# A graph kernel's edge table laid out over 125 partitions in place of 128

### Which function is being tuned?

```python
x = _layernorm(x + L0(x, edge_index, edge_attr_16, ...))   # relu([x[dst], ea16] @ W1 + b1) @ W2 + b2, summed by src
x = _layernorm(x + L1(x, edge_index, ...))                 # attention, softmax over the edges of one src
x = _layernorm(x + L2(x, src, dst, edge_weight, ...))      # x[dst] * weight, summed by src, @ W
x = _layernorm(x + L3(x, edge_attr_32, ...))               # relu(x[src] + ea32), summed by dst, MLP
```

### What was edited?

The 25,000 edges are laid out as 125 partitions of 200. The loads of the edges' data, ScalarE's copies and the store to `attN` act on 125 partitions and are single DMAs; the gather of x still runs over 128 partitions, with the last three index rows zero, and is 200 calls. The store is cut in 8 pieces instead of 7. The tail memsets of VectorE go; GpSimd clears the index tile.

```diff
-ER = 196
-EL = EDGES - (P - 1) * ER
-EG = 7
+EP, ER = 125, 200
+EG = 8
...
-            sp.wait_ge(tails_set, 1)
-            natural(nat_dst, dst, ids_in)
             sp.wait_ge(keys_set, 1)
+            sp.dma_start(nat_dst[0:EP, :], dst.rearrange("(p r) -> p r", r=ER)).then_inc(ids_in, 16)
+            sp.wait_ge(keys_set, 2)
             flat_keys(flat_src, src, src_in)
             flat_keys(flat_dst, dst, dst_in)
-            sp.wait_ge(tails_set, 2)
-            natural(nat_w, ew, nat_in)
-            natural(nat16, ea16, nat_in)
-            natural(nat32, ea32, nat_in)
+            sp.dma_start(nat_w, ew.rearrange("(p r) -> p r", r=ER)).then_inc(nat_in, 16)
+            sp.dma_start(nat16, ea16.rearrange("(p r) w -> p (r w)", r=ER)).then_inc(nat_in, 16)
+            sp.dma_start(nat32, ea32.rearrange("(p r) w -> p (r w)", r=ER)).then_inc(nat_in, 16)
...
                 sp.dma_start(attN.rearrange("(p r) w -> p (r w)", r=ER)[:, i * ER8 * ATT:(i + 1) * ER8 * ATT],
-                             nat_att[:, i * ER8 * ATT:(i + 1) * ER8 * ATT]).then_inc(attn_out, 16)
+                             nat_att[0:EP, i * ER8 * ATT:(i + 1) * ER8 * ATT]).then_inc(attn_out, 16)
...
+            nc.gpsimd.memset(nat_dst, 0).then_inc(keys_set, 1)
             nc.gpsimd.memset(work[:, 3200:3712].bitcast(I32), int(PAD) - 1000).then_inc(keys_set, 1)
...
-            pool.wait_ge(ids_in, 32)
+            pool.wait_ge(ids_in, 16)
             for r in range(ER):
                 gather(nat_att[:, r * ATT + XD:r * ATT + XD + F], x, nat_dst, r, ax[r // ER8])
...
-            v.memset(nat_dst[P - F:P, EL:ER], 0).then_inc(tails_set, 1)
-            v.memset(nat_w[P - F:P, EL:ER], 0.0)
-            v.memset(nat16[P - F:P, EL * 16:ER * 16], 0.0)
-            link(v.memset(nat32[P - F:P, EL * F:ER * F], 0.0))
-            dve.sem_inc(tails_set, 1)
```

More of the change, by code:

```diff
@@ L162, in dram @@
             return nc.dram_tensor(name, shape, dt, kind="Internal").ap()
-        attN = dram("attN", (P * ER, ATT))
+        attN = dram("attN", (EDGES, ATT))
         attS = dram("attS", (ROWS, ATT))
@@ L194, in build @@
         work = sb("work", [P, 8 * W])
-        nat32, nat_w, nat_dst = big[:, 0:ER * F], big[:, J:J + ER], big[:, J + 256:J + 256 + ER].bitcast(I32)
+        nat32, nat_w, nat_dst = big[0:EP, 0:6400], big[0:EP, 6400:6600], big[:, 6600:6800].bitcast(I32)
         flat_src, flat_dst = (work[:, a:a + SC].bitcast(I32) for a in (3200, 3456))
@@ L198, in build @@
         nat_att = big[:, 4 * J - ER * ATT:4 * J]
-        nat16 = work[:, 0:ER * 16]
-        assert 4 * J - ER * ATT >= J + 512 and ER * 16 <= 3200 and 4224 + 2 * SC <= 7 * W
+        nat16 = work[0:EP, 0:3200]
+        assert 4 * J - ER * ATT >= 6800 and 4224 + 2 * SC <= 7 * W
         NS, NE, PF, QB = (sb(n, [P, J], U8) for n in ("not_start", "not_end", "first_seg", "last_seg"))
@@ L267, in build @@
         keys_set = sem("keys_set")
-        tails_set = sem("natural_tails_set")
         src_in, dst_in, ids_in = sem("src_in"), sem("dst_in"), sem("dst_ids_in")
@@ L678, in _ @@
             act.preload_act_table_set("natural_log_exp_and_others")
-            act.wait_ge(nat_in, 16 * 6)
-            rows = nat_att.rearrange("p (r w) -> p r w", w=ATT)
+            act.wait_ge(nat_in, 16 * 3)
+            rows = nat_att[0:EP, :].rearrange("p (r w) -> p r w", w=ATT)
             nc.scalar.activation(rows[:, :, A16:A16 + 16], nat16.rearrange("p (r w) -> p r w", w=16), ACT.Copy).then_inc(nat_rows, 1)
```

### What does the profiler show before the change?

The page is one execution under the profiler, slowest core; times in us unless marked ns, Lnnn a source line. Parts: engine busy times, 40 slices in busy tenths (PEclk is TensorE's granted clock), DMA queues, the critical chain, the costliest instruction groups (busy, mean ns, idle before and its releaser), DMA issues.

```text
span 2650.5 us, 13528 instructions
## 1 busy us (share of the span) xinstructions
PE 960.4 (36%) x3694; PEld 562.5 (21%) x3694; DVE 1243.2 (47%) x2401; ACT 514.0 (19%) x888; POOL 1473.3 (56%) x1457
## 2 busy tenths in 40 slices
PE   0100010110138666547556453526666636500000
PEld 0000000000024434312334332314444413300000
DVE  7700679778862633344642550267777662200000
ACT  0001000000013344100243231116656512200000
POOL 4777277777774472000472067520777077777777
PEclk9999999999999879767788686869888868855555
DMA  0115522220022112000112316312333100000000
GB/s 24 39 40 200 187 69 52 70 64 13 12 69 77 57 41 66 7 19 0 55 45 76 133 58 169 97 36 68 88 87 95 40 12 12 11 11 11 11 11 11
DMA packets 107127, 148.47 MB, mean 56 GB/s; under 512 B 54747, under 2 KB 74787, under 8 KB 102308
## 3 DMA queue, kind: packets, MB, share of 16 engines
q1 hardware_dynamic: 45842, 79.50, 8.8%
q0 software_dynamic: 46080, 34.22, 6.9%
q10 hardware_dynamic: 15120, 33.83, 3.6%
HBM read 80.55 MB, written 67.68 MB: 56 GB/s over the span
## 4 chain that ended last, share of the span: by engine, by line
DVE 23%; PE 22%; POOL 21%; issue 11%; SPq 9%; ACT 7%; DMA 6%; POOLq 0%; DVEq 0%; ACTq 0%
POOL out L565 15%; PE ps L865 10%; DVE rest L1303 5%; SPq L362 4%; DVE rest L1304 4%; POOL work L560 3%; DMA edge_rows<-attS 3%; SPq L380 3%; ACT big L703 3%; POOL upd L565 3%; DVE big L1599 2%; PE ps L931 2%; PE ps L928 2%; PE ps L936 2%; PE ps L977 2%
## 5 line engine op out<-in xcount | busy, mean ns | idle before, releaser
L560 POOL DMA_INDIRECT work<-table,from x132 | 147.5, 1118 | 493.9 <-SPq L501 454.5
L555 POOL DMA_INDIRECT big<-row,src_row x196 | 206.8, 1055 | 196.6 <-ACT work L653 113.0
L565 POOL DMA_INDIRECT out<-rest,src_end x196 | 203.1, 1036 | 127.0 <-DMA out<-big 64.9
L555 POOL DMA_INDIRECT big<-attN,edge_id x196 | 193.9, 989 | 101.8 <-issue 61.3
L555 POOL DMA_INDIRECT big<-in_x,src_id x196 | 200.1, 1021 | 62.6 <-issue 62.6
L555 POOL DMA_INDIRECT big<-in_x,big x196 | 186.5, 952 | 82.8 <-issue 59.5
L565 POOL DMA_INDIRECT out<-big,dst_end x196 | 193.0, 985 | 66.2 <-issue 64.7
L977 PE MATMUL ps<-ident,rest 128*128 128x128 f32 x160 | 50.3, 441 | 470.5 <-DVEq L1296 470.5
L1303 DVE TENSOR_TENSOR rest<-rest 128x128 f32<-128x128 f32 (+1 forms) x510 | 171.3, 336 | 17.6
L1304 DVE TENSOR_TENSOR rest<-rest 128x128 f32<-128x128 f32 (+1 forms) x510 | 166.1, 326 | 0.0
L1568 DVE SCALAR_TENSOR_TENSOR big<-ps,cols,work 128x896 f32<-128x896 f32 x42 | 48.3, 1151 | 216.4 <-ACT work L672 216.4
(11 more groups left out here) (315 smaller groups left out, 2510.4 us busy)
## 6 DMA issues: line engine op xcount, KB each, us to landing
edge_rows<-attS SPq DMA_DIRECT2D x21, 1134.0 KB
big<-in_x ACTq DMA_DIRECT2D x49, 256.0 KB, 3.0
out<-big ACTq DMA_DIRECT2D x49, 256.0 KB, 2.1
row<-work SPq DMA_DIRECT2D x7, 1344.0 KB
table<-work SPq DMA_DIRECT2D x21, 448.0 KB, 2.4
attN<-big SPq DMA_DIRECT2D x7, 1134.0 KB, 14.9
attS<-big ACTq DMA_DIRECT2D x7, 1134.0 KB, 4.3
work<-upd SPq DMA_DIRECT2D x14, 448.0 KB, 3.3
```

The source lines that it names most:

```text
L555: nc.gpsimd.indirect_dma_start(out=o, out_offset=None, in_=t, in_offset=bass.IndirectOffsetOnAxis(ap=index[:, m:m + 1], axis=0)).then_inc( ...
L560: nc.gpsimd.indirect_dma_start(out=o, out_offset=None, in_=t, in_offset=bass.IndirectOffsetOnAxis(ap=index[:, m:m + 1], axis=0), bounds_ch ...
L565: nc.gpsimd.indirect_dma_start(out=t, out_offset=bass.IndirectOffsetOnAxis(ap=index[:, m:m + 1], axis=0), in_=i, in_offset=None, bounds_ch ...
```

### How long did it take before?

| what | before |
|---|---|
| time, median of 3 runs | 2660.54 us (2659.81 to 2661.94) |
| the profiled execution: time, span | 2652.32 us, 2650.5 us |
| busy: PE, VectorE, ScalarE, GpSimd | 960.4, 1243.2, 514.0, 1473.3 us |
| chain by engine: VectorE, PE, GpSimd, SyncE's queue | 23%, 22%, 21%, 9% |

### Did it help?

Change in run time: -4.1%.

The time falls from 2660.3 to 2550.5 us (medians of 4 runs each, 2547.2 to 2553.5 after); the ratio is 0.9586, 95% interval 0.9569 to 0.9602. The profiled execution took 2547.2 us with a span of 2545.4 us, 105.1 us under the span before.

What follows compares the result with a forecast made beforehand. GpSimd's chain was taken to set the end: 41 us of its own gain plus the slack of 62 start the updates 103 us earlier, with later layers unchanged: 2660.5 - 103 = about 2557 us, range 2535 to 2590.

Steps and rivals of the forecast that it cites:

- Two chains run side by side, and GpSimd's has 62 us to spare: Until about 900 us, VectorE's sorts beside GpSimd's gathers: last gather ends at 832 us, first update starts at 894.6.
- The sorts come 120 to 155 us earlier, more than GpSimd can follow, so GpSimd sets the end: VectorE's sorts, with SyncE's queue free before the first ends: 120 to 155 us earlier, leaving GpSimd to set the end.
- GpSimd gains 41 us of its own: GpSimd's gathers before layer 0's updates: earlier start and shorter gap, less four more calls, gain 41 us.
- 20 at the start: GpSimd's first gather: starts some 20 us earlier, at about 8 us instead of 28.
- 5 for four calls: GpSimd's gathers: four more calls cost 5 us.
- 26 at the gap before the second gather: Between the last x gather and first `attN` gather: 41 us shrinks to about 15, as stores follow the gathers closely.
- The updates start 103 us earlier, and that reaches the end: Layer 0's updates: start 103 us earlier with the slack of 62 used up; layers behind unchanged, so about 2557 us.
- The strongest way to slower: 125 partitions crawl at 28 GB/s; `attN` store takes 175 us, second gather some 130 later: about 2730 us; slower 0.06.

### Why was the prediction right?

The change was forecast at 2557 us within 2535 to 2590, and took 2550.5 us. The mechanism was right; that the sum came so near is in part luck, as its terms missed by a few us each way.

The main cause of the gain is the partition count of the loads of the edges' own data, above all of the two attribute loads. Over 127 partitions they crawled at about 28 GB/s and held SyncE's queue for 30 and 87 us, and all behind them with it: weights, zeroing, the sorted keys, the masks, the stores of the edge table. When only the loads over 127 partitions (these two, the ids and the weights) were cut into 112 and 15 partitions, with the old layout of 196 edges, its tails and clears kept, the kernel took 2556.4 us against 2656.0 in the same session, a ratio of 0.962; the whole change has 0.959. In the other direction, when the changed kernel's attribute loads were cut into 113 and 12 partitions, the loads crawled at 29 GB/s and held the queue for 25 and 83 us again, and the kernel took 2616.6 us. The tails over one partition, which carry the long holds in the chain of waits before the change, were not the cause: behind a load over 112 and one over 15 partitions each takes 0.25 us. The hold is shown at an issue behind the load that causes it: before the change the first attribute load over 127 partitions took 0.25 us of the queue and the tail behind it 30.11.

What the new layout adds to that is little. GpSimd starts 17.7 us sooner than with the loads alone cut, but four more gathers of x and a slower end of the store take more than half of it back, and its updates start only 8 us sooner.

The Trainium skill ("DMA: Bandwidth & Descriptors", in the section "Why a DMA increments its semaphore by 16 and not by 1") says that a DMA runs on as many engines as the largest number up to 16 that divides the outermost sizes. By that it is one engine for 113 and 127 partitions, five for 125 and sixteen for 112. The trace agrees in that 113 and 127 partitions have about the same rate (29 and 28 GB/s), and in direction for 125 (105 GB/s, 3.8 times as much and not five, with weight loads in the same stretch) and for 112 with 15 (188 GB/s). No row here shows how many engines a load used.

Step by step:

- *Two chains run side by side, and GpSimd's has 62 us to spare.* Right. The last gather's distance to the first update fell from 63.3 to 1.3 us.
- *The sorts come 120 to 155 us earlier, more than GpSimd can follow, so GpSimd sets the end.* Right, and 1 us beyond its range: the sorted keys left 156 us earlier, at 117.4 us, and layer 0's table was first stored 154 us earlier. That GpSimd sets the end was tried from both sides. With its first gather started 62 us later the updates came 61 us later and the span grew by 64.5 us; with the sorted keys leaving 35 us later the updates came 5 us later.
- *GpSimd gains 41 us of its own: 20 at the start, less 5 for four calls, and 26 at the gap before the second gather.* The start gave 22.1 us and the gap 28.8 (12.6 us were left, not 15). The gathers of x at the destinations took 8.9 us more instead of 5, since the calls also came at 1.276 us instead of 1.256 each (253.9 us over 199 steps, 245.0 over 195). The gathers at the sources took 5.3 us more, which the forecast did not have; those of the edge table 0.6 us less. In all 37 us instead of 41.
- *The updates start 103 us earlier, and that reaches the end.* They start 99.3 us earlier, and the stretch behind them is 5.8 us shorter, within the 1750 to 1758 us that it took in the six profiled kernels, so the span is 105.1 us shorter. The medians differ by 109.8 us, as the profiled execution before lies 8.0 us under its median of 2660.3 and the one after 3.3 us under its own. That the forecast of 103 us lies near both is luck to the extent of these few us.
- *The strongest way to slower was that 125 partitions crawl like 127, about 2730 us.* They did not: the loads had 105 GB/s, and the last store to the edge table landed 9.3 us after its issue. The store over 125 partitions in 8 pieces is still slower to end than the one over 128 in 7: with that one and the 112-partition loads its last piece landed after 4.1 us, and the gap before the second gather was 6.7 us against 12.6 in the changed kernel.

### What carries over to other kernels?

A load over a prime number of partitions (here 127 and 113) can take a quarter of a microsecond of its queue itself and still hold everything behind it there. Being odd is not what does it: 125 had 105 GB/s. Look in the timeline for an issue that lasts tens of microseconds, and try another partition count for the transfer ahead of it. A wait taken away is worth the slack of the chain beside it and no more: read when the other chain arrives at the place where both meet (here 62 us, against 156 us that the sorts gained), and add what the change does for that chain itself (here 37 us).

### What did the runs show of the hardware?

GpSimd's gather calls are stretched while VectorE scans, which the forecast did not have. The gathers at the sources run beside layer 0's scans (VectorE instructions that carry a value along a row) from 632.8 us on, their last 161 us, and before the change only from 786.7 us on, their last 45 us. Calls that start inside such a scan take 1.6 to 2.7 us where the median is 0.94: 14 of the 196 calls, and 4 before the change. By the lengths of all stretched calls less that median, an estimate, stretching cost this round about 20 us after and 15 us before, and the difference matches the 5.3 us that it took longer. VectorE's and GpSimd's timeline of the kernel after, around 735 us:

```profile
733.45 2.08 DVE L1580 TENSOR_TENSOR_SCAN big<-not_end,big 128x896 f32<-128x896 uint8 x1
734.59 1.69 POOL L542 DMA_INDIRECT big<-in_x,src_id  x1 [0.30 <-issue]
735.57 1.09 DVE L1631 SCALAR_TENSOR_TENSOR big<-not_end,big 128x896 f32<-128x896 uint8 x1
736.59 0.94 POOL L542 DMA_INDIRECT big<-in_x,src_id  x1 [0.30 <-issue]
736.69 2.08 DVE L1580 TENSOR_TENSOR_SCAN big<-not_end,big 128x896 f32<-128x896 uint8 x1
737.84 1.69 POOL L542 DMA_INDIRECT big<-in_x,src_id  x1 [0.30 <-issue]
```

A call that starts inside one of these scans ends 0.75 to 0.77 us after the scan does (734.59 + 1.69 = 736.28 against 733.45 + 2.08 = 735.53; 739.53 against 738.77), while one that starts just ahead of a scan, at 736.59, takes its usual 0.94 us, and the scan its usual 2.08. The Trainium skill ("SBUF — State Buffer", in the section "SBUF: two separate sides") has VectorE operations with two SBUF inputs and GpSimd operations that read SBUF shut each other out of a shared port. The trace fits that in one direction, with up to 1.7 us per call; in the other it does not, as a scan that starts just behind a call is no longer for it. That the port is the cause is not shown: no run here took the scan away.
